# Two softmax reciprocals on VectorE moved within a step that also works on a graph row

**Profile.** One profiled execution on the slowest core, in us unless ns is written; L12 is line 12 of the kernel. 1 busy time (PEld: TensorE's weight loads), 2 busy tenths in 40 slices (PEclk: granted clock), 3 DMA queues, 4 the chain that ended last, 5 costly groups with the idle time before them and its releaser, 6 DMA issues.

```text
span 4539.2 us, 54401 instructions
## 1 busy us (share of the span) xinstructions
PE 2788.8 (61%) x14056; PEld 2078.4 (46%) x14056; DVE 3421.2 (75%) x12471; ACT 1870.7 (41%) x4101; POOL 3228.3 (71%) x3340
## 2 busy tenths in 40 slices
PE   4555667677786466745675456744676366754577
PEld 3444545555554345533454244533455244533455
DVE  5888888877787677767777677767777677777774
ACT  3444445555554234522354234522344234532344
POOL 0777776665577777777777777777777777777774
PEclk9767888888898678957898678966889668976789
DMA  3454544444433333333333333333333333333332
GB/s 81 116 134 131 139 128 114 112 113 106 104 101 107 106 105 106 107 106 106 105 106 108 105 105 106 107 106 105 106 106 108 105 105 106 107 107 109 109 109 67
DMA packets 173875, 490.04 MB, mean 108 GB/s; under 512 B 55117, under 2 KB 62923, under 8 KB 170219
## 3 DMA queue, kind: packets, MB, share of 16 engines
q0 software_dynamic: 159744, 436.42, 33.9%
q1 hardware_dynamic: 13802, 49.92, 4.4%
HBM read 484.42 MB, written 1.70 MB: 107 GB/s over the span
## 4 chain that ended last, share of the span: by engine, by line
POOL 43%; issue 18%; PE 16%; DVE 14%; ACT 5%; DMA 3%; SPq 0%; POOLq 0%; DVEq 0%; ACTq 0%
POOL gath L422 43%; DVE psV L1105 5%; PE psO L562 4%; PE psO L501 4%; PE psS L584 3%; DMA gath<-in_kv_table,rowi 3%; DVE rneg L1143 2%; PE psT L484 2%; ACT short L795 1%; ACT srow L693 1%; PE psT L543 1%; ACT prT L647 1%; DVE topi L974 1%; DVE found L972 1%; DVE part L1033 1%
## 5 line engine op out<-in xcount | busy, mean ns | idle before, releaser
L422 POOL DMA_INDIRECT gath<-in_kv_table,rowi x3328 | 3226.7, 970 | 1262.8 <-issue 992.6
L1105 DVE SCALAR_TENSOR_TENSOR psV<-gath,wmix,psV 128x256 f32<-128x256 f32 x2912 | 1395.8, 479 | 526.6 <-DMA gath<-in_kv_table,rowi 504.5
L562 PE MATMUL psO<-vals,prT 128*128 128x128 f32 x5616 | 950.3, 327 | 958.5 <-ACT prT L647 958.5
L562 PEld LDWEIGHTS psO<-vals,prT 128*128 128x128 f32 x5616 | 862.8, 236 | 1024.0 <-ACT prT L647 914.1
L584 PE MATMUL psS<-keys,qT 128*128 128x512 f32 (+3 forms) x1568 | 849.7, 694 | 239.9 <-ACT keys L647 239.9
L647 ACT ACTIVATE prT<-psT 128x512 f32<-128x512 f32 (+3 forms) x979 | 513.0, 547 | 602.2 <-PE psT L543 419.5
L584 PEld LDWEIGHTS psS<-keys,qT 128*128 128x128 f32 x1568 | 312.5, 227 | 696.4 <-issue 260.8
L647 ACT ACTIVATE srow<-psS 128x512 f32<-128x512 f32 (+2 forms) x628 | 342.7, 553 | 418.9 <-PE psS L584 352.6
L543 PE MATMUL psT<-ident,srow 128*128 128x128 f32 x2256 | 373.5, 299 | 0.0
L734 ACT ACTIVATE fexp<-fin,fneg 128x16 f32<-128x16 f32 x208 | 63.7, 306 | 745.0 <-DVE fneg L1005 744.7
L1143 DVE TENSOR_REDUCE rneg<-srow 128x1 f32<-128x3072 f32 (+25 forms) x162 | 324.4, 2003 | 18.9 <-ACT srow L647 18.8
(11 more groups left out here) (147 smaller groups left out, 4030.8 us busy)
## 6 DMA issues: line engine op xcount, KB each, us to landing
gath<-in_kv_table,rowi POOLq DMA_INDIRECT x3328
srow<-in_adj SPq DMA_DIRECT2D x24, 1455.6 KB, 9.5
srow<-in_adj SPq DMA_DIRECT2D x23, 207.9 KB, 11.1
out_x<-xs SPq DMA_DIRECT2D x25, 64.0 KB
keys<-in_adj SPq DMA_DIRECT2D x1, 1455.6 KB, 14.5
vals<-in_adj SPq DMA_DIRECT2D x1, 1455.6 KB, 20.0
wq_now<-in_Wq SPq DMA_DIRECT2D x8, 64.0 KB, 2.2
wo_now<-in_Wo SPq DMA_DIRECT2D x8, 64.0 KB, 2.0
```

The costliest lines, as they stand in the source:

```text
L422: pool.indirect_dma_start(gath[:, q, k, :], None, kv_table, bass.IndirectOffsetOnAxis(ap=rowi[:, q, k:k + 1], axis=0))\
L562: one = mm(psO[:, 0:D], prT[:, turn_parity(first, i, c), b * P:(b + 1) * P], vals[:, own(first, i), j, :], start=(j == 0), stop=(j == tile ...
L1105: one = v.scalar_tensor_tensor(dst, gath[:, q, k, :], wmix[:, q, k:k + 1], kv_sum, ALU.mult, ALU.add)
```

**Timings so far.**

| what | before |
|---|---|
| time, median of 3 runs | 4543.12 us (4542.24 to 4546.3) |
| time of the profiled execution | 4541.08 us |
| its span | 4539.2 us |
| TensorE busy | 2788.8 us, 61% |
| VectorE busy | 3421.2 us, 75% |
| ScalarE busy | 1870.7 us, 41% |
| GpSimd busy | 3228.3 us, 71% |
| mean granted TensorE clock | 0.804 |

**Computes.**

```python
x = x + _L0_gnn_ref(_layernorm(x), adj, W, a)
x = x + _L0_ffn_ref(_layernorm(x)[None], Wq_pk, pk_keys, Wq, keys_table, values_table, Wo)[0]
# graph attention
Wh = h @ W
e = Wh @ a[:d_out] + (Wh @ a[d_out:]).T
e = jnp.where(e > 0, e, ALPHA * e)
attention = jax.nn.softmax(jnp.where(adj > 0, e, NEG_FILL), axis=1)
return jax.nn.elu(attention @ Wh)
# product-key attention
q = (x @ Wq).reshape(b, n, HEADS, DIM) * DIM ** (-0.5)
kv_scores, indices = _pk(x, Wq_pk, pk_keys)        # top 16 of 128 x 128 key pairs, softmax
k = jnp.einsum('bnhk,bnhkd->bnhd', kv_scores, keys_table[ind])
v = jnp.einsum('bnhk,bnhkd->bnhd', kv_scores, values_table[ind])
attn = jax.nn.softmax(causal(jnp.einsum('bihd,bjhd->bhij', q, k)), axis=-1)
return jnp.einsum('bhij,bjhd->bhid', attn, v) @ Wo
```

**Modification.** The reciprocal of a tile's sum (`tile_denominator`) stood first in every two-head step. It now stands behind `row_mask2` in a step that masks a graph row, behind `row_end` in a step that ends one, and at the end of `largest` in the other two-head steps, as it did in the steps of the later heads. The reciprocal of the graph row's sum (`row_denominator`) moves from the start of `largest` to its end.

```diff
-                    if duo(first, i):
-                        tile_denominator()
                     if e is not None:
                         row_norm(e)
                     if m is not None:
                         row_mask1(m)
                         row_mask2(m)
+                        tile_denominator()
                         row_mask3(m)
                     mix(0)
...
                     mix(4)
                     if r is not None:
                         row_end(r)
+                        tile_denominator()
 
                     def largest():
-
-                        if m is not None:
-                            row_denominator(m)
                         if there(-1):
                             dve.wait_ge(s_ready, cbase + (chunk0(first, i) + 2))
                             v.tensor_reduce(rneg[:, 1 - q:2 - q],
...
                             v.tensor_tensor(xs[:, u, :], xs[:, u, :], ps_y, ALU.add).then_inc(y_added, 1)
-                        if not duo(first, i):
+                        if m is None and r is None:
                             tile_denominator()
+                        if m is not None:
+                            row_denominator(m)
```

**Forecast.** The prediction bounded the gain near 80 us by ScalarE's waits for VectorE (58.1 and 22.3 us over the graph rows). It took about two thirds, 53 us, off the time before, giving 4490 us, range 4462 to 4520 us.

**After the run.** The kernel now needs 0.67% less time.

The changed kernel takes 4515.60 us (median of 4 runs, 4509.20 to 4518.97) against 4544.71 us for the kernel before on the same chip (4 runs, 4542.24 to 4546.67). The ratio is 0.9933, with a 95% interval of 0.9919 to 0.9947: faster by 0.67%, about 29 us. The profiled execution took 4509.20 us with a span of 4507.4 us. The work is the same: VectorE is busy 3421.2 us in both profiles and GpSimd 3228.3 us before, 3230.1 us after.

What follows compares the result with a forecast made beforehand.

Steps and rivals of the forecast that it cites:

- VectorE's search for the best keys starts about 3.6 us earlier: In a step ending a graph row, the search could begin close to 914.95 instead of 918.57, about 3.6 us earlier.
- About 1 us of that kept in the step's time: In the step shown, ScalarE waits just 1.08 us for the search's negated maximum, so the path keeps about 1 us.
- Nothing for moving the graph row's reciprocal behind the maximum: The row's denominator comes later, but ScalarE needs it only after seven chunk copies; nothing counted.
- nothing for the six two-head steps behind the graph rows: Six two-head steps after the last graph row get the tile's reciprocal later; nothing allowed, as later heads' steps already do.
- A bound near 80 us from ScalarE's waits on VectorE: Over the graph rows: 58.1 us for the negated maximum in 20 steps, 22.3 us for row_end's variance in 7.
- two thirds of it kept, 53 us: Share of the bound near 80 us, over the graph rows, expected as gain: about two thirds, 53 us.
- The reason given for the third of the 80 us that would be lost: Some waits exceed what VectorE's shift can pay, and ScalarE and TensorE's own chain of scores takes over.
- The way to a slower kernel, 0.4 us a step through later reciprocals: ScalarE's scaled output and TensorE's accumulator held about 0.4 us in some 46 steps: 4561 us; slower by over 0.2%: 0.04.

**Why the prediction was right in direction and too large in size.**

The forecast was about 53 us less, 4490 us with 4462 to 4520 us as the range. The measured gain was 29 us, and 4515.60 us lies near the slow end of the range.

The main cause: in a step that ends a graph row, VectorE waited for ScalarE's exponential of a tile only to take its reciprocal, with sums and the row's ending ready behind that wait. With the reciprocal behind the row's ending, and nothing else moved, the kernel took 0.9941 of the time before (4526.55 against 4552.51 us); with the other two moves and not this one it took 0.9992. The full change took 0.9933, 29 us less.

- **VectorE's search for the best keys starts about 3.6 us earlier in the late row-ending step that was read: right.** After the change it began 3.66 us earlier, counted from the row's last exponential.
- **About 1 us of that kept in the step's time, since ScalarE waited only 1.08 us for VectorE: right.** From the end of row 18 to that of row 21 the change saved 3.60 us, 1.2 us a row.
- **Nothing for moving the graph row's reciprocal behind the maximum, nothing for the six two-head steps behind the graph rows: borne out.** These and the move in the masking step together gave 0.9992 (0.9982 to 1.0001). Before the change, VectorE's wait for the row's sum was 12.0 us in the graph rows; that it fell to 0.6 us bought nothing that can be measured.
- **A bound near 80 us from ScalarE's waits on VectorE, and two thirds of it kept, 53 us: this step failed.** The waits, 58.1 us for the search's negated maximum and 22.3 us for the row's variance, were added over all graph rows, as if VectorE set the pace wherever ScalarE waited for it. But 36.4 us of the first and all of the second lay in rows 3 to 11. There GpSimd's gathers set the pace: VectorE was itself held by them, and what it no longer waited for ScalarE it waited for gathered rows (15.4 us before the change, 33.2 after). Those rows saved 0.95 us. With a quarter of the gathers left out, they saved 20.46 us.
- **The same sum was no bound behind row 11 either.** There 21.7 us of these waits remained (58.1 - 36.4), and 27.35 us were saved. In rows 12 to 18 the waits were 17.8 us and the saving 23.78 us. What the sum left out is TensorE: ahead of its products with the values it idled 24.7 us before and 11.1 after, and the same 322 products took 53.2 us before and 42.3 after, at a mean granted clock of 0.81 and 0.85.
- **That the time fell inside the range is partly luck.** Far too much was counted in rows 3 to 11 and too little behind them. Two thirds of the 21.7 us and the 0.95 us of rows 3 to 11 would give, as an estimate, 15.4 us less than before, or 4529 us, outside the range.
- **The reason given for the third of the 80 us that would be lost, ScalarE's and TensorE's own chain: not where the loss lay.** From the end of row 21 to that of row 25 the time is 229.50 us before and 229.53 us after, while VectorE's wait for the tile's exponential fell from 42.1 to 4.8 us and others came in its place. ScalarE's and TensorE's chain may hold those rows; no run shows it. But ScalarE had waited for VectorE only 0.8 us there, so the sum had hardly anything in those rows to lose.
- **The way to a slower kernel, 0.4 us a step through later reciprocals: did not come.** In the graph rows ScalarE waited for the tile's reciprocal once, 2.2 us.

In the trace the gathers fill GpSimd in rows 3 to 11: 271.4 us busy and 75.6 us of issue in 347.9 us. On what such a line spans, the Trainium skill says, in Perfetto Trace Analysis, section "DMA Instruction — SWDGE (GPSIMD)", that the end the profiler reports for such an instruction is that of the descriptors' generation, not of the data's movement. No run here shows that end apart from the transfer's; in that stretch the DMA engines' mean share is 0.50.

What stays open: from row 3 to row 11 the single profiled runs differ by several microseconds (347.9 us with the full change, 357.7 us with the one move alone, 351.3 us with the other two), so they do not tell whether the two smaller moves add anything to the main one there. And no run held TensorE's clock fixed, so what part of the saving in rows 12 to 18 the higher clock gave, and why it rose, is not shown.

**What to carry to other kernels.**

An engine that runs in order should meet its waits as late as their users allow: a cheap instruction that waits for another engine goes behind the work that is ready. What that is worth is summed by stage, not over the whole span: in each stage, first look for the engine that never waits (here GpSimd in rows 3 to 11), and count a removed wait only where that engine is the one that waited or was waited for. A wait that is removed ahead of a full engine comes back under another name, as 17.8 us did here. And one engine's waits are no upper bound: where no engine is full, the engines behind it can gain as well, as TensorE did in rows 12 to 18.

**What was not expected of the hardware.**

Single gathers on GpSimd took far longer than their median of 946 ns beside VectorE's masking passes. In the timeline of the changed kernel:

```profile
354.60 0.95 POOL L422 DMA_INDIRECT gath<-in_kv_table,rowi  x1 [0.30 <-issue]
355.85 6.16 POOL L422 DMA_INDIRECT gath<-in_kv_table,rowi  x1 [0.30 <-DVE rowi L1042]
```

while VectorE ran:

```profile
355.56 1.89 DVE L919 TENSOR_SCALAR srow<-srow 128x3327 f32<-128x3327 int32 x1
357.36 3.83 DVE L924 SCALAR_TENSOR_TENSOR srow<-wh,srow 128x831 f32<-128x831 f32 x4
```

The long gather starts 0.29 us behind the first pass and ends at 362.01, 0.8 us after the second. It is not a single case. Of the kernel before's gathers between 150 and 1260 us, 588 met none of the three masking passes (lines 919, 924 and 933), and the longest of them took 1.12 us. Of the 135 that met one, 72 took over 1.2 us, up to 7.45 us. The Trainium skill (GPSIMD Engine Reference, section "Specifications") says that GpSimd shares its SBUF interfaces with VectorE, with contention where a VectorE instruction runs in a 2-port mode or has two SBUF inputs. The trace agrees by the times alone: the second pass reads two tiles. That the long gathers lie beside masking passes is shown; no run here took the passes away from beside the gathers, so the cause is argued.
